# A fused state-space and mixture-of-experts layer on one core: moments and convolution's product placed between B products, and GpSimd's end-of-turn work in another order

### Which function is being tuned?

```python
xn = x * rsqrt(mean(x*x) + 1e-6) * norm_w
x_branch, gate = split(xn @ W_in.T)
xc = silu(causal_conv4(x_branch) + conv_b)
dt = soft_clamp(softplus(xc @ W_dt.T + b_dt), 0.001, 0.1, 0.5)
Bp, Cp = xc @ W_B.T, xc @ W_C.T
dA = exp(soft_clamp(dt[..., None] * A, -8, 8, 0.5)); dB = dt[..., None] * Bp[:, :, None, :]
for t in range(L):                       # state h: 512 channels x 16 for each sequence
    h = h * dA[t] + dB[t] * xc[t]
    fac = minimum(20 / (norm(h) + 1e-8), 1)
    h = where(t % 10 == 0, h * fac, h)   # every tenth step
    y[t] = einsum('bdn,bn->bd', h, Cp[t]) + D_param * xc[t]
x = layernorm(x + (x + scale * (y * silu(gate)) @ W_out.T))
x = layernorm(x + experts(x))            # top 2 of 8, with capacity
```

### What was edited?

VectorE: in slots with u even, the first B product (`mult(q, u)`) now comes ahead of the slot's other work instead of behind it; so it stands ahead of the convolution's product XC in slot 6. In slot 14 the two `bn_stats` of the rows VV come behind that product, and the two `bn_aggr` behind the second B product; both stood in slot 13, directly behind the operation that writes VV. GpSimd in slot 14: the normalised x (XN) comes ahead of the norm's power instead of behind it, and the work on the rows (negated mean, power of the variance, two scalings of VV) comes behind the slot's product of states instead of first. ScalarE: `DUE` gives slot 0 seven tanh instead of three, and slot 2 three instead of seven.

```diff
--- before.py
+++ after.py
@@ -368,7 +368,7 @@
             eng.activation(SC[:, 1:2], SC[:, 0:1], ACT.Tanh, scale=0.5).then_inc(s_prea, 1)
             eng.wait_ge(s_pre, PRE_C)
 
-            DUE = [0, 3, 3, 10, 12, 18, 19, 27, 35, 41, 43, 50, 56, 56, 58, 64, 64]
+            DUE = [0, 7, 7, 10, 12, 18, 19, 27, 35, 41, 43, 50, 56, 56, 58, 64, 64]
 
             def exp_a(j, n):
 
@@ -636,6 +636,8 @@
                 for s in range(16):
                     r, u = s // 4, s % 4
                     q = 4 * i + r
+                    if live and u % 2 == 0:
+                        mult(q, u)
                     if s == 6 and ok(i + 2):
                         j = i + 2
                         eng.wait_ge(s_th, j + 1)
@@ -646,10 +648,21 @@
                             XC[:, j % 2].rearrange("p (m a) b t -> p m (a b t)", m=2),
                             TB[:].rearrange("p (m a) b t -> p m (a b t)", m=2), 1.0, BOTH,
                             ALU.add, ALU.mult).then_inc(s_xc, 1)
+
+                    if s == 14 and ok(i - 1):
+                        j = i - 1
+                        eng.wait_ge(s_v, j + 1)
+                        for g in range(2):
+                            eng.bn_stats(BN[:, g], VV[:, g]).then_inc(s_bn, 1)
                     if live and u % 2 == 0:
-                        mult(q, u)
                         carry(q, u)
                         mult(q, u + 1)
+                    if s == 14 and ok(i - 1):
+                        eng.wait_ge(s_bn, 2 * i)
+                        if i > 1:
+                            eng.wait_ge(s_sd, i - 1)
+                        for g in range(2):
+                            eng.bn_aggr(MVR[:, g], BN[:, g]).then_inc(s_mv, 1)
                     if u == 2 and 1 <= q <= NQ - 2:
                         norm_sum(q - 1)
 
@@ -684,14 +697,6 @@
                         eng.scalar_tensor_tensor(
                             VV[:].rearrange("p a b -> p (a b)"), XR[:].rearrange("p a b -> p (a b)"), 2.0,
                             PZ[0:80, :], ALU.mult, ALU.add).then_inc(s_v, 1)
-                        eng.wait_ge(s_v, j + 1)
-                        for g in range(2):
-                            eng.bn_stats(BN[:, g], VV[:, g]).then_inc(s_bn, 1)
-                        eng.wait_ge(s_bn, 2 * (j + 1))
-                        if j > 0:
-                            eng.wait_ge(s_sd, j)
-                        for g in range(2):
-                            eng.bn_aggr(MVR[:, g], BN[:, g]).then_inc(s_mv, 1)
                     if s == 15 and ok(i + 1):
                         j = i + 1
                         eng.wait_ge(s_tg, j + 1)
@@ -729,18 +734,6 @@
                         j = i + 2
                         eng.wait_ge(s_cv, 2 * (j + 1))
                         eng.tensor_copy(XB[:, :, :, 0:3], XB[:, :, :, 20:23]).then_inc(s_halo, 1)
-                    if s == 14 and ok(i - 1):
-
-                        j = i - 1
-                        eng.wait_ge(s_mv, 2 * (j + 1))
-                        eng.tensor_scalar(NM[:], MVR[:, :, 0], -1.0, 0.0, ALU.mult, ALU.add).then_inc(s_ve, 1)
-                        eng.tensor_scalar(SD[:], MVR[:, :, 1], 1.0, 1e-5, ALU.mult, ALU.add).then_inc(s_ve, 1)
-                        eng.wait_ge(s_ve, 2 * (j + 1))
-                        eng.tensor_tensor(SD[:], SD[:], HALF[0:80, 0:2], ALU.pow).then_inc(s_sd, 1)
-                        eng.wait_ge(s_sd, j + 1)
-                        for g in range(2):
-                            eng.tensor_scalar(VV[:, g], VV[:, g], NM[:, g:g + 1], SD[:, g:g + 1],
-                                              ALU.add, ALU.mult).then_inc(s_x2, 1)
                     if s == 10 and ok(i + 2):
                         j = i + 2
                         eng.wait_ge(s_ex, 4 * (j + 1))
@@ -752,6 +745,13 @@
                             eng.wait_ge(s_z64, 64 * (j - 1))
                             eng.wait_ge(s_u, 2 * j - 1)
                         eng.tensor_scalar(DT[:, j % 2], TA[:], 0.0495 / 0.5, 0.0505, ALU.mult, ALU.add).then_inc(s_dt, 1)
+                    if s == 14 and ok(i + 3):
+                        j = i + 3
+                        eng.wait_ge(s_rs, j + 1)
+                        if j >= 2:
+                            eng.wait_ge(s_gt, 2 * (j - 1))
+                        eng.tensor_tensor(XN[:, j % 2], XT[:, j % 2], RST[:].unsqueeze(1).to_broadcast([128, 2, 160]),
+                                          ALU.mult).then_inc(s_xn, 1)
                     if s == 1 and ok(i) and i > 0:
                         j = i
                         eng.wait_ge(s_sg, j)
@@ -770,13 +770,6 @@
                         eng.tensor_tensor(CAR[:], H[:, p % 3].rearrange("p u (a t) -> p u a t", t=11)[:, :, :, 10],
                                           FC[:, p % 2].unsqueeze(2).to_broadcast([128, 4, 64]),
                                           ALU.mult).then_inc(s_car, 1)
-                    if s == 14 and ok(i + 3):
-                        j = i + 3
-                        eng.wait_ge(s_rs, j + 1)
-                        if j >= 2:
-                            eng.wait_ge(s_gt, 2 * (j - 1))
-                        eng.tensor_tensor(XN[:, j % 2], XT[:, j % 2], RST[:].unsqueeze(1).to_broadcast([128, 2, 160]),
-                                          ALU.mult).then_inc(s_xn, 1)
                     if i == NB - 2 and s == 0:
 
                         k = cols(NC - 1)
@@ -790,6 +783,18 @@
                             eng.wait_ge(s_cb[q % 2], one(q))
                         eng.wait_ge(s_scan, 4 * q + u + 1)
                         eng.tensor_tensor(h, h, cb, ALU.mult).then_inc(s_hc, 1)
+                    if s == 14 and ok(i - 1):
+
+                        j = i - 1
+                        eng.wait_ge(s_mv, 2 * (j + 1))
+                        eng.tensor_scalar(NM[:], MVR[:, :, 0], -1.0, 0.0, ALU.mult, ALU.add).then_inc(s_ve, 1)
+                        eng.tensor_scalar(SD[:], MVR[:, :, 1], 1.0, 1e-5, ALU.mult, ALU.add).then_inc(s_ve, 1)
+                        eng.wait_ge(s_ve, 2 * (j + 1))
+                        eng.tensor_tensor(SD[:], SD[:], HALF[0:80, 0:2], ALU.pow).then_inc(s_sd, 1)
+                        eng.wait_ge(s_sd, j + 1)
+                        for g in range(2):
+                            eng.tensor_scalar(VV[:, g], VV[:, g], NM[:, g:g + 1], SD[:, g:g + 1],
+                                              ALU.add, ALU.mult).then_inc(s_x2, 1)
 
         def tensor_program(eng):
             def y_sum(q, n0, n1):
```

### What did one profiled run look like?

The page is one execution under the profiler, slowest core; times in us unless marked ns, Lnnn a source line. Parts: engine busy times, 40 slices in busy tenths (PEclk is TensorE's granted clock), DMA queues, the critical chain, the costliest instruction groups (busy, mean ns, idle before and its releaser), DMA issues. The chain is left out here.

```text
span 2793.6 us, 50775 instructions
## 1 busy us (share of the span) xinstructions
PE 2601.1 (93%) x16812; PEld 2390.9 (86%) x16812; DVE 2397.1 (86%) x3391; ACT 2245.1 (80%) x5074; POOL 2132.6 (76%) x2237
## 2 busy tenths in 40 slices
PE   5899999999999999999999999999999976899992
PEld 4799999999999999999999999999999975677762
DVE  2899999999999999999999999999999997221224
ACT  5899999999999999999999999999999971111113
POOL 0788888888888888888888888888888883434314
PEclk9899999999999999999999999999999987999996
DMA  1222222222222222222222222222222222134226
GB/s 61 69 73 80 83 70 80 78 75 82 70 84 80 75 81 73 78 83 72 79 78 76 82 70 84 78 76 82 72 78 79 72 79 96 42 98 102 61 49 252
DMA packets 145746, 225.65 MB, mean 81 GB/s; under 512 B 37836, under 2 KB 84684, under 8 KB 144332
## 3 DMA queue, kind: packets, MB, share of 16 engines
q1 hardware_dynamic: 123044, 188.95, 22.1%
q0 software_dynamic: 9216, 12.59, 2.6%
q10 hardware_dynamic: 13224, 20.86, 2.2%
HBM read 189.27 MB, written 33.05 MB: 80 GB/s over the span
## 5 line engine op out<-in xcount | busy, mean ns | idle before, releaser
L792 POOL TENSOR_TENSOR H<-H,CB 128x640 f32<-128x640 f32 (+1 forms) x832 | 1216.8, 1477 | 199.9 <-DVE H L610 199.8
L610 DVE TENSOR_TENSOR_SCAN H<-DA,PM 128x704 f32<-128x704 f32 (+1 forms) x832 | 1309.9, 1595 | 0.0
L514 ACT ACTIVATE DA<-DT,SM 128x160 f32<-128x160 f32 (+1 forms) x3328 | 1107.0, 422 | 1.6 <-POOL DT L754 0.3
L815 PE MATMUL YB<-H,ID 128*128 128x160 f32 (+1 forms) x6656 | 1043.9, 309 | 0.0
L815 PEld LDWEIGHTS YB<-H,ID 128*128 128x128 f32 x6656 | 982.4, 191 | 16.0 <-issue 11.2
L579 DVE TENSOR_TENSOR PM<-PM,BB 128x640 f32<-128x640 f32 (+1 forms) x832 | 674.0, 810 | 0.0
L377 ACT ACTIVATE DA<-DA 128x2560 f32<-128x2560 f32 (+1 forms) x206 | 477.8, 2320 | 1.7
L821 PE MATMUL PAZ<-XN,RB 128*128 128x160 f32 x1664 | 254.9, 307 | 0.9 <-DVE VV L684 0.9
L831 PEld LDWEIGHTS PAZ<-XB,CD 128*128 128x128 f32 x1664 | 237.5, 188 | 16.8
L765 POOL TENSOR_TENSOR FC<-SN,HALF 128x4 f32<-128x4 f32 x206 | 232.9, 1130 | 21.3 <-DVE SN L617 7.1
L840 PE MATMUL PAZ<-XC,RB 128*128 128x160 f32 x1664 | 243.0, 299 | 3.9 <-DVE XC L645 3.9
(11 more groups left out here) (157 smaller groups left out, 2816.3 us busy)
## 6 DMA issues: line engine op xcount, KB each, us to landing
BB<-Bd SPq DMA_DIRECT2D x208, 320.0 KB, 3.4
CB<-Cd SPq DMA_DIRECT2D x208, 320.0 KB, 3.2
W<-in_w ACTq DMA_DIRECT2D x16, 1024.0 KB, 7.8
XT<-in_xT SPq DMA_DIRECT2D x52, 160.0 KB, 2.2
XR<-in_xp SPq DMA_DIRECT2D x208, 40.0 KB
X2d<-VV SPq DMA_DIRECT2D x208, 40.0 KB
YA<-VV SPq DMA_DIRECT2D x208, 40.0 KB
HI<-YA SPq DMA_DIRECT2D x6, 1024.0 KB, 9.9
```

The lines of the kernel that those rows point to most:

```text
L514: eng.activation(DA[:, c0 + k0:c0 + k1, :, a, m, 1:11].rearrange("p c b t -> p b c t"), DT[:, j % 2, a].rearrange("p b (c t) -> p b c t", ...
L610: eng.tensor_tensor_scan(H[:, q % 3, u, 0:n], decays(c, g)[:, u], DBX(u)[:, 0:n], 0.0, ALU.mult, ALU.add).then_inc(s_scan, 1)
L792: eng.tensor_tensor(h, h, cb, ALU.mult).then_inc(s_hc, 1)
L815: mm = eng.matmul(yv, ID[:], hv[:, :, :, n, 0:w], start=False, stop=n == 15)
```

### How long did it take before?

| | before |
|---|---|
| median of 3 runs | 2795.13 us (2794.41 to 2800.89) |
| profiled execution | 2795.66 us, span 2793.6 us |
| TensorE busy | 2601.1 us, 93% |
| VectorE busy | 2397.1 us, 86% |
| ScalarE busy | 2245.1 us, 80% |
| GpSimd busy | 2132.6 us, 76% |

### What did the forecast say?

The prediction took VectorE to bound the loop of states; savings of 0.11 + 0.12 us and 0.10 us sum to 0.33 us a turn, by 52 turns 17 us, giving 2,779 us, range 2,771 to 2,792 us.

### What happened to the run time?

The edit hardly moved the run time (-0.33%).

The kernel after takes 2787.24 us (median of 9 runs, 2784.43 to 2788.49) against 2795.14 us before (9 runs, 2794.41 to 2800.89): 7.9 us less. The ratio, estimated from all runs, is 0.9967 with a 95% interval of 0.9956 to 0.9977; the means stand 9.3 us apart, and the medians alone give 0.9972. That is faster, inside the forecast range, and half of the forecast gain of 16 us. On which side of the forecast's line of 0.3% it lies these runs do not decide, as the interval goes from 0.23% to 0.44%. The profiled executions stand 11.0 us apart (2795.66 and 2784.63 us); the medians are used for the size, and the profile for the length of one turn.

The account below looks back on a forecast made before the run.

Parts of the forecast that it names:

- the forecast's line of 0.3%: Whole kernel: chances given as faster by over 0.3% 0.77, within 0.3% 0.16, slower by over 0.3% 0.07.
- VectorE bounds the loop: Loop of states: VectorE was said to set its time, busy 1,896.7 of 1,900 us, with TensorE next.
- The gaps behind VV and behind the moments, 0.11 and 0.12 us: VectorE, VV to moments to aggregates: B products in between bring starts to 0.58 and 0.67 us, saving 0.11 + 0.12 us.
- The gap ahead of XC, 0.10 us: VectorE ahead of XC: a B product between scan and XC brings the overlap back, 0.10 us a turn.
- The sum, 0.33 us a turn and 17 us: VectorE, each turn: the savings total 0.33 us, by 52 turns 17 us, with no arithmetic removed.
- GpSimd's order buys VectorE nothing: GpSimd's reordered work: idle time mostly waits for scans, 162.5 of 1,900 us, so its order gives VectorE nothing directly.
- TensorE as the strongest danger: TensorE's matmuls on XC: later XC and state product might cost 1.3 us, 0.9 hidden; turn 0.4 us longer, about 2,816 us.

### Why the prediction held in direction and range, and missed half of the size

**The main cause.** The kernel got 7.9 us faster because VectorE, which has next to no idle time in the loop, passes from one operation to the next sooner, by 0.37 us a turn, and 52 turns pass. Of this 0.24 us come from two pairs whose second operation needed the first and which now have a B product in between, and 0.08 us from a scan behind which VectorE no longer has to wait for ScalarE's tanh; the rest are sizes of 0.01 to 0.04 us. It got only 7.9 us faster because VectorE's two products DT x XC of a turn take 0.22 us more, held by GpSimd's product of states. With these two products moved to where GpSimd has no product running the time was 2774.09 us, and with the same move in the kernel before it was 2795.41 us: without the holding the change is worth 21.3 us. That the holder is GpSimd's product of states is shown by a third kernel, in which DT x XC stands one place earlier. In slot 2 it starts 0.2 us sooner, beside that product alone, and takes 0.19 us more to the next start (0.727 us). That kernel took 2807.31 us; about half of the added time is this, the rest a wait for a B product in slot 6.

**VectorE bounds the loop: right.** Its busy time is 1,896.7 of 1,900 us before and 1,900.0 after, and what it saved net, 0.15 us a turn, is what the turn got shorter by, 0.16 us.

**The gaps behind VV and behind the moments, 0.11 and 0.12 us: right.** They measured 0.115 and 0.122 us. Each is 0.035 us of idle time and 0.08 us of lost overlap. With the moments put back behind VV in slot 13, and all else as after, the turn grew by 0.25 us. The Trainium skill, page "VectorE: DVE Perf Modes", section "The DRAIN you can't avoid", reports for a chain of eight copies that a semaphore after each costs nothing extra. Here a wait on the operation just ahead did cost: the same VV passes on after 0.694 us to an operation that waits for it and after 0.579 us to one that does not; the measurement decides. The kind of the follower is not what costs: behind an independent B product the moments start after 0.734 us, the aggregates after 0.731 and XC after 0.716.

**The gap ahead of XC, 0.10 us: right in size, wrong in its cause.** The prediction put it down to the B product that comes ahead of XC. The scan ahead of it did pass on 0.08 us sooner, and XC itself 0.01 us. But with XC put back ahead of the B product the time was 2787.24 us, the same as after, the turn 43.12 us against 43.10, and the scan still passed on in 1.53 us. What counts is ScalarE: before, its tanh ended at 1041.86 us and XC started at 1041.89; after, it ends 1.4 us before the scan does, in either order. Of ScalarE's own work only the list of the decays' tanh was changed; that this is what brings XC's tanh forward is argued from the trace (ScalarE's wait of 1.1 us a turn ahead of RST is gone, and four of the decays' tanh stand in its place), and the list was not run alone.

**The sum, 0.33 us a turn and 17 us: the step that failed.** It took the savings as the whole change and held the duration of every other operation constant. The savings came to 0.37 us. Left out was a term of 0.22 us a turn, 11 us in all: DT x XC went from 0.413 to 0.493 us in slot 6 and from 0.400 to 0.538 us in slot 2. Net 0.15 to 0.16 us, by 52 about 8 us. The direction held because the savings were larger than this term; the prediction had not weighed the one against the other, and that part is luck.

**What holds DT x XC.** It reads both its inputs from SBUF, and so does GpSimd's product of states. When GpSimd's product still runs for 0.22 to 0.62 us at its start, VectorE goes on 0.27 us after its end (0.49 to 0.89 us to the next start); where none runs, 0.38 us. It works the other way too: GpSimd's power that starts 0.13 to 0.22 us into a DT x XC takes 1.21 to 1.30 us, and 1.03 us otherwise. The Trainium skill has the rule on the page "SBUF — State Buffer": by the section "Who interferes with whom" a VectorE instruction with two SBUF inputs contends with a GpSimd instruction that reads SBUF, and by the section "SBUF: two separate sides" whichever of the two starts first has the shared ports for its whole instruction. The traces agree for a product that runs on for 0.22 us or more; with 0.05 to 0.11 us left the cost was only 0.02 to 0.03 us.

**GpSimd's order buys VectorE nothing: wrong.** The prediction reasoned that GpSimd waits 162.5 of 1,900 us for scans and so has time enough. That idle time lies in other slots; from slot 14 to slot 2 GpSimd has no gap over 0.18 us before and none over 0.11 us after. With its old order put back the later moments made it wait 1.57 us, VectorE then waited 1.00 us for the carried states, and the kernel took 2858.54 us. So the new order is what lets the moments stand later.

**Why the product meets DT x XC now.** The order of GpSimd's work changed, its amount did not, and so it can't follow a faster VectorE. Counted from the start of VV in slot 13, VectorE starts DT x XC of slot 2 after 14.07 us before and after 13.81 us in the changed kernel, and GpSimd ends its product of states after 14.12 and 14.07 us. With DT x XC one place earlier it started after 13.61 us, and GpSimd's product ended after 14.07 us all the same. With the moments put back behind VV and GpSimd's new order kept, GpSimd's power waited 0.24 us for VectorE's sum of the norms, both engines came later (14.06 and 14.32 us), and DT x XC kept its 0.535 us: in the new order a slower VectorE delays GpSimd too. In slot 6 it is as in slot 2: VectorE arrives 0.1 us sooner, GpSimd's product does not, and DT x XC gives 0.08 us of it back; this is read from the two traces and was not isolated by a run.

**TensorE as the strongest danger: it did not come.** The prediction named a slower turn if XC, now behind a B product, reached TensorE too late. XC ends 0.6 us later against its scan, and TensorE's weight loads wait for it 10.8 us in 45 turns, 0.24 us each; its wait of 0.7 us a turn for ScalarE's square still stands behind that.

### What carries over to other kernels?

On an engine without idle time, count start to next start and not durations: each of two dependent pairs here cost 0.12 us that an independent neighbour in between gave back. Before adding such savings up, list the VectorE operations with two SBUF inputs and ask what GpSimd runs at the moment each starts, in the new order; they are the points at which GpSimd sets VectorE's time though no wait shows. If such an operation has freedom of place, put it where GpSimd is waiting for VectorE anyway: here that was worth about 13 us (0.246 us a turn; 2787.24 to 2774.09 us, with the kernel before at 2795.14 and 2796.80 us beside them), more than the change itself.

### What did the runs show of the hardware?

- A hold shows in no view of waits: the held instruction is only longer (494, 600 and 779 ns as group means before, after, and with GpSimd's old order put back, and 462 ns where nothing holds it), and counts as busy.
- The hold ends with GpSimd's instruction: the next start on VectorE comes 0.27 us after that end, whatever the overlap. 0.45 us of overlap gave 0.727 us to the next start, 0.62 us gave 0.892 us, against 0.383 us with none, so the cost is the overlap less about 0.11 us.
- An overlap of about 0.1 us or less costs 0.02 to 0.03 us only (0.400 and 0.412 us against 0.383 us).
- A wait for the operation just ahead showed as 0.035 us of idle time a turn on VectorE (1.53 us in 44 turns, once for each of two pairs) and cost 0.12 us of the turn; the other 0.08 us are the overlap that independent neighbours have.
